# Three of four list groups searched in the first steps of the mixture, and GpSimd's work in pairs of quads

### Which function is being tuned?

```python
def _L0_ffn_ref(x, Wg, W1, b1, W2, b2):
    b, l, h = x.shape                             # 64, 252, 128
    e = Wg.shape[1]                               # 8
    k = min(max(int(l * C / e), 1), l)            # 63
    S = jax.nn.softmax(x @ Wg, axis=-1)
    St = jnp.swapaxes(S, 1, 2)
    G, I = jax.lax.top_k(St, k)
    ex = jnp.take_along_axis(x[:, None], I[..., None], axis=2)
    hmid = jax.nn.gelu(jnp.einsum('bekh,ehf->bekf', ex, W1) + b1[None, :, None, :], approximate=False)
    out = jnp.einsum('bekf,efh->bekh', hmid, W2) + b2[None, :, None, :]
    vals = G[..., None] * out
    new_x = jnp.zeros_like(x).at[jnp.arange(b)[:, None, None], I].add(vals)
    return new_x
...
h = h + _L0_attn_ref(_layernorm(h, axis=-1), L0_attn_W_proj, L0_attn_W_filt)
h = h + _L0_ffn_ref(_layernorm(h, axis=-1), L0_ffn_Wg, L0_ffn_W1, L0_ffn_b1, L0_ffn_W2, L0_ffn_b2)
```

### What was edited?

The lists and tables now live over both functions. Only group 0 (`EARLY = 1`) is searched in `attach_and_choose`, two rounds a turn; groups 1 to 3 are searched by VectorE in steps 0 to 6 of the mixture (3, 3, 4, 4, 4, 3 and 3 rounds), and their finds are turned and made into tables in steps 3, 5 and 7, in a PSUM bank that the output products also use. GpSimd makes the deviations of two quads with one set of four operations, and issues one gather of the first two mixture steps a turn, beginning at turn 23, instead of all sixteen at the end. The ring of logits' banks grows from 2 to 3, and that of the probabilities shrinks from 2 to 1; some lags of the pipeline change.

```diff
+QG = 8
+BG = 2 * QG
+NBG = NQ // QG
+ROUNDS = SLOTS // 8
+EARLY = 1
...
+def search_round(dve, ch, lists, g, r):
+
+    st, work, vals, ids, both_v, both_i = lists[:6]
+    left = st[:, g, :] if r == 0 else work[:, g % 2, :]
+    found = slice(8 * r, 8 * r + 8)
+    ch.link(dve.max(vals[:, g, found], left))
+    ch.link(dve.max_index(ids[:, g, found], vals[:, g, found], left))
+    if r < ROUNDS - 1:
+        ch.link(dve.match_replace(work[:, g % 2, :], vals[:, g, found], left, -1.0))
+        return None
+    ch.link(dve.memset(vals[:, g, TOPK:SLOTS], 0.0))
+    dve.tensor_copy(both_i[:, g % 2, :, :], ids[:, g, :].unsqueeze(1).to_broadcast([128, 2, SLOTS]))
+    return dve.tensor_copy(both_v[:, g % 2, :, :], vals[:, g, :].unsqueeze(1).to_broadcast([128, 2, SLOTS]))
+
+
+def take_picks(dve, ch, picks, lists, g, p_v, p_i):
+
+    slot_token, slot_gate, slot_row = picks
+    first_row, rowf = lists[6:]
+    cols = slice(g * BG * EP, (g + 1) * BG * EP)
+    for p in range(2):
+        lanes = slice(p * SLOTS, (p + 1) * SLOTS)
+        dve.tensor_copy(slot_gate[lanes, cols], p_v[lanes, :].rearrange("s (n p) -> s p n", p=2)[:, p, :])
+        m = dve.tensor_copy(slot_token[lanes, cols], p_i[lanes, :].rearrange("s (n p) -> s p n", p=2)[:, p, :])
+    ch.link(m)
+    ch.link(dve.tensor_tensor(rowf[:, cols], slot_token[:, cols], first_row[:, cols], ALU.add))
+    return dve.tensor_copy(slot_row[:, cols], rowf[:, cols])
...
+        def of_early(step):
+            def take(n):
+                if n % QG == QG - 1 and n // QG < EARLY:
+                    step(n // QG)
+            return take
...
-            turns(((7, of_group(turn_probs)), (8 + ROUNDS, of_group(turn_picks)), (0, back), (1, logits)))
+            turns(((0, back), (1, logits), (8, of_group(turn_probs)), (10 + ROUNDS // 2, of_early(turn_picks))))
...
-                act.wait_ge(rstd_done, n + 1)
+                act.wait_ge(rstd_done, n // 2 + 1)
...
-            turns(((3, copy_features), (1, normed), (5, of_group(exponent))))
+            turns(((3, copy_features), (1, normed), (6, of_group(exponent))))
...
             def rstd(n):
-                u = n % U
+
+                if n % 2 == 0:
+                    return
+                two = slice(n % U - 1, n % U + 1)
                 pool.wait_ge(var_done, n + 1)
                 since(pool, xn_ready, n - U + 1)
                 apart(pool)
...
-                pc.link(pool.tensor_tensor(out=lrs[:, u, :], in0=lve[:, u, :], in1=nhalf[:, :], op=ALU.pow))
...
+                pc.link(pool.tensor_tensor(out=lrs[:, two, :], in0=lve[:, two, :], in1=nhalf[:, :, :], op=ALU.pow))
...
-            turns(((0, rstd),))
-            pool.wait_ge(tables, 1)
...
+            def gather(m):
+
+                c, b = m // G, m % G
+                if m == 0:
+                    pool.wait_ge(tables, 1)
+                    pool.tensor_copy(rows[:, 0, :], slot_row[:, 0:G * EP]).then_inc(rows_copied, 1)
+                    pool.wait_ge(rows_copied, 1)
+                    for u in range(U):
+                        pool.wait_ge(xn_out[u], 16)
+                    apart(pool)
+                pool.indirect_dma_start(xs[:, c, b, :], None, xn_dram[0:G * L, :],
+                                        bass.IndirectOffsetOnAxis(ap=rows[:, 0, b * EP + c:b * EP + c + 1], axis=0)).then_inc(xs_in[c], 16)
+
+            def gathers(n):
+                if n < 2 * G:
+                    gather(n)
+
+            turns(((0, rstd), (QG + 11 + ROUNDS // 2, gathers)))
...
-            turns(((0, join), (4, keep_logits), (5, of_group(shift)), (6, of_group(share)), (7, of_group(keep_probs)))
-                  + tuple((8 + r, of_group(search(r))) for r in range(ROUNDS))
-                  + ((8 + ROUNDS, of_group(keep_picks)),))
...
+            turns(((0, join), (5, keep_logits), (6, of_group(shift)), (7, of_group(share)), (9, of_group(keep_probs)))
+                  + tuple((10 + r // 2, of_early(search(r))) for r in range(ROUNDS))
+                  + ((11 + ROUNDS // 2, of_early(keep_picks)),))
...
+        LATE = [(g, r) for g in range(EARLY, NBG) for r in range(ROUNDS)]
+        ROUNDS_AT = (0, 3, 6, 10, 14, 18, 21, len(LATE))
+        PICKS_AT = (3, 5, 7)
+        OUTS_BEHIND = {0: 1, 1: 2, 3: 3}
...
+            pool.wait_ge(tables, 1)
+            group(2, 0)
+            group(3, 1)
+            pool.wait_ge(tables, NBG - EARLY)
+            with pool.Fori(2, NGR // 2) as t:
...
             def out(q, i, p, c):
                 pe.wait_ge(y_done, i * (2 * EP) + 2 * EP)
                 pe.wait_ge(back_ready, q + 1)
+                if isinstance(q, int) and q in OUTS_BEHIND:
+                    pe.wait_ge(tables, OUTS_BEHIND[q])
...
+            def turn_picks(n):
+
+                pe.wait_ge(picked, n + 1)
+                since(pe, tables, n)
+                if n > 0:
+                    pe.wait_ge(h_added, PICKS_AT[n] - EP)
+                for r, of in enumerate((both_i, both_v)):
+                    m = pe.transpose(p_o[:, r * 128:(r + 1) * 128], of[:, (n + EARLY) % 2, :, :].rearrange("p c s -> p (c s)"), ident[:, :])
+                m.then_inc(picks_t, 1)
...
                     if not (first and c == 0):
                         down(s - 1, (c - 1) % EP)
+                    if isinstance(s, int) and s in PICKS_AT:
+                        turn_picks(PICKS_AT.index(s))
                     if not (last and c == EP - 1):
                         turn(s + 1, (c + 1) % EP)
...
+            def search(n):
+                g, r = LATE[n]
+                m = search_round(dve, Chain(dve, round_step, n, 3), lists, g, r)
+                if r == ROUNDS - 1:
+                    m.then_inc(picked, 1)
+
+            def keep_picks(n):
+                dve.wait_ge(picks_t, n + 1)
+                take_picks(dve, Chain(dve, table_step, n, 2), picks, lists, n + EARLY, p_o[:, 128:256], p_o[:, 0:128]).then_inc(tables, 1)
+                dve.wait_ge(tables, n + 1)
...
                     if not first:
                         places(s - EP, i - 1, c)
+                    if isinstance(s, int) and s in (5, 6):
+                        searches(s)
                     if not (first and c == 0):
                         keep_y(s - 1, i if c else i - 1, p if c else 1 - p, (c - 1) % EP)
+                    if isinstance(s, int) and s in PICKS_AT:
+                        keep_picks(PICKS_AT.index(s))
+                    if isinstance(s, int) and s < 5:
+                        searches(s)
+
+            def searches(s):
+                for n in range(ROUNDS_AT[s], ROUNDS_AT[s + 1]):
+                    search(n)
```

More of the change, by code:

```diff
@@ L581, in _, with attach_and_choose @@
                         m.then_inc(prod_done, 1)
-def attach_and_choose(nc, k, d, ident, h0_dram, att_dram, h, xn_dram, picks, weights0, first):
+def attach_and_choose(nc, k, d, ident, h0_dram, att_dram, h, xn_dram, picks, lists, weights0, first):
     ctx = ExitStack()
@@ L591, in attach_and_choose @@
         WL = 96
[L592 to L595, removed]
         G = 8
@@ L607, in attach_and_choose @@
         lbi = k.sb(ctx, "lbi_d", [HALF, U, QT])
-        nhalf = k.sb(ctx, "nhalf_d", [HALF, QT])
+        nhalf = k.sb(ctx, "nhalf_d", [HALF, 2, QT])
         s_tok = k.sb(ctx, "s_tok", [HALF, NBG, 2, BG, E])
         mx = k.sb(ctx, "mx", [HALF, 2, 2 * BG])
[L611 to L619, removed]
+        st, both_v, both_i, first_row = lists[0], lists[4], lists[5], lists[6]
+        slot_row = picks[2]
         rows, xs, xs_in = first
         p_x = [k.ps(ctx, f"p_xd{r}") for r in range(2)]
-        p_l = [k.ps(ctx, f"p_l{r}") for r in range(2)]
-        p_s = [k.ps(ctx, f"p_s{r}") for r in range(2)]
+        p_l = [k.ps(ctx, f"p_l{r}") for r in range(3)]
+        p_s = k.ps(ctx, "p_s")
         p_v = k.ps(ctx, "p_v")
@@ L722, in logits @@
                 pe.wait_ge(xt_copied, n + 1)
-                since(pe, log_copied, n - 1)
+                since(pe, log_copied, n - 2)
                 for j in range(QT):
-                    m = pe.matmul(p_l[n % 2][0:HALF, j * WL:(j + 1) * WL], xt[:, n % U, j * HALF:(j + 1) * HALF],
+                    m = pe.matmul(p_l[n % 3][0:HALF, j * WL:(j + 1) * WL], xt[:, n % U, j * HALF:(j + 1) * HALF],
                                   wg0[:, :], start=True, stop=True)
@@ L730, in turn_probs @@
                 pe.wait_ge(probs, g + 1)
-                since(pe, s_kept, g - 1)
+                since(pe, s_kept, g)
                 for half in range(2):
-                    m = pe.transpose(p_s[g % 2][:, half * HALF:(half + 1) * HALF],
+                    m = pe.transpose(p_s[:, half * HALF:(half + 1) * HALF],
                                      s_tok[:, g, half, :, :].rearrange("t b e -> t (b e)"), ident[0:HALF, 0:HALF])
@@ L769, in _ @@
             ch = Chain(pool, pool_step)
-            ch.link(pool.memset(nhalf[:, :], -0.5))
+            ch.link(pool.memset(nhalf[:, :, :], -0.5))
             def rstd(n):
-                u = n % U
```

(58 more changed lines are left out.)

### What does the profiler show before the change?

The page is one execution under the profiler, slowest core; times in us unless marked ns, Lnnn a source line. Parts: engine busy times, 40 slices in busy tenths (PEclk is TensorE's granted clock), DMA queues, the critical chain, the costliest instruction groups (busy, mean ns, idle before and its releaser), DMA issues. The chain is left out here.

```text
span 1696.8 us, 41503 instructions
## 1 busy us (share of the span) xinstructions
PE 1507.0 (89%) x13241; PEld 1204.8 (71%) x13242; DVE 964.0 (57%) x2813; ACT 768.5 (45%) x1558; POOL 750.1 (44%) x1134
## 2 busy tenths in 40 slices
PE   8679999996765799999999699999999964999999
PEld 5469999996654478777787555556556533999998
DVE  3766357535788245545455467777777762333333
ACT  7824331432743333323332256667667631444443
POOL 0324333433645677666666214555555563111111
PEclk9889999998755899999999899999999976999999
DMA  6620663366754211111110301111111112333333
GB/s 163 187 84 15 177 173 105 83 176 163 225 150 131 75 53 50 46 46 48 47 45 14 119 20 32 45 45 37 42 36 44 38 44 88 103 100 104 102 102 93
DMA packets 147702, 146.23 MB, mean 86 GB/s; under 512 B 40488, under 2 KB 133858, under 8 KB 147058
## 3 DMA queue, kind: packets, MB, share of 16 engines
q1 hardware_dynamic: 131954, 115.32, 23.2%
q0 software_dynamic: 15616, 29.20, 6.4%
HBM read 95.63 MB, written 48.81 MB: 85 GB/s over the span
## 5 line engine op out<-in xcount | busy, mean ns | idle before, releaser
L945 POOL DMA_INDIRECT xs_f<-xn_dram,rows x240 | 228.1, 950 | 114.1 <-issue 67.2
L1871 ACT ACTIVATE hid_i<-p_ui,b1e 128x256 f32<-128x256 f32 x280 | 117.6, 471 | 177.6 <-PE p_ui L1824 175.9
L1609 DVE TENSOR_TENSOR probs_g<-p_sc,decay 126x1008 f32<-126x1008 f32 x128 | 153.7, 1201 | 61.7 <-PE p_sc L1376 60.8
L1565 POOL DMA_INDIRECT xs_dram<-xs,idx x128 | 128.9, 1007 | 84.1 <-DVE idx L1677 44.5
L505 PE MATMUL p_c<-x_buf,toep 126*126 126x128 f32 x768 | 149.5, 276 | 8.7 <-POOL toep L541 3.3
L506 PE MATMUL p_c<-x_buf,toep 126*126 126x128 f32 x768 | 147.1, 273 | 0.0
L1070 ACT ACTIVATE hid<-p,b 128x512 f32<-128x512 f32 x128 | 88.0, 687 | 127.4 <-PE p L1001 126.4
L1835 PE MATMUL p_yi<-w,hid_i 128*128 x1120 | 138.0, 277 | 1.3 <-issue 0.8
L1824 PE MATMUL p_ui<-xt_i,w1e 128*128 128x256 f32 x560 | 134.4, 383 | 1.3 <-issue 1.3
L1835 PEld LDWEIGHTS p_yi<-w,hid_i 128*128 128x128 f32 x1120 | 130.5, 192 | 4.6 <-issue 4.0
L1012 PEld LDWEIGHTS p<-w,hid 128*64 128x64 f32 x2048 | 111.1, 137 | 23.6 <-ACT hid L1070 17.4
(11 more groups left out here) (243 smaller groups left out, 3046.4 us busy)
## 6 DMA issues: line engine op xcount, KB each, us to landing
toep<-filt_dram SPq DMA_DIRECT2D x192, 158.0 KB, 3.3
xs_i<-xs_dram SPq DMA_DIRECT2D x70, 128.0 KB, 2.0
h_i<-h_dram SPq DMA_DIRECT2D x70, 128.0 KB, 2.0
out<-res SPq DMA_DIRECT2D x70, 128.0 KB, 1.7
h_dram<-ht SPq DMA_DIRECT2D x32, 252.0 KB
xn_dram<-xn_d SPq DMA_DIRECT2D x32, 252.0 KB
h_dram<-h SPq DMA_DIRECT2D x32, 252.0 KB
patch<-in_x SPq DMA_DIRECT2D x64, 113.2 KB
```

Source lines behind the costliest of these rows:

```text
L945: pool.indirect_dma_start(xs[:, c % 2, b, :], None, xn_dram[:, :], bass.IndirectOffsetOnAxis(ap=rows[:, p, b * EP + c:b * EP + c + 1], axi ...
L1565: pool.indirect_dma_start(xs_dram[:, :], bass.IndirectOffsetOnAxis(ap=idx[:, w, j:j + 1], axis=0), xs[:, w, j * F:(j + 1) * F], None).then ...
L1609: dve.tensor_tensor(probs[:, n % 2, :, :].rearrange("t (r p) x -> t r (p x)", p=2), p_s[0:HALF, :, 0:2 * HALF], decay[:, :, :].rearrange(" ...
L1871: m = act.activation(hid[:, u, c, :], p_u[u][c // 2][:, c % 2 * RB:(c % 2 + 1) * RB], ACT.Relu, bias=b1e[:, u, c:c + 1])
```

### How fast was the old version?

| | us |
|---|---|
| median of 3 runs | 1697.53 (1697.43 to 1697.91) |
| the profiled execution | 1698.63 |
| its span in the trace | 1696.8 |
| TensorE busy in the span | 1507.0 (89%) |
| VectorE busy | 964.0 (57%) |
| ScalarE busy | 768.5 (45%) |
| GpSimd busy | 750.1 (44%) |

### What happened to the run time?

Change in run time: +0.37%.

The changed kernel takes 1702.22 us, the median of 6 runs (1700.83 to 1708.5), against 1697.38 us before: a recorded ratio of 1.0037, 95% interval 1.0024 to 1.0051 (the two medians alone are 4.8 us apart, a ratio of 1.0029). It is 0.3 to 0.4% slower, where 1680.5 us was forecast.

A forecast was written before the change was run, and what follows sets the result against it. VectorE was taken to pace the first stage and TensorE to be the limit in the mixture after the stalls. 31 us gained less 14 us of stalls made 17 us, so 1680.5 us, range 1669 to 1692; faster 0.92.

The forecast's parts named there:

- 31 us won in the first stage: Stage before the mixture: last join 13 us earlier, and another 18 us from a shorter tail behind it.
- 14 us lost in the mixture: First mixture: TensorE's stalls of 4 us in step 4, 8 in step 5, 2 around step 7.
- VectorE sets the pace: First stage: VectorE limits it, a quad taking 2.8 us before the searches join in.
- the 90 of the sum: First stage: last join after 27 x 2.8 + 14 = 90 us, 13 us earlier than before.
- the strongest way to a slower time: First stage paced by loads and ScalarE, 12 us won; mixture stalls 21 us; about 1706 us; slower had 0.04.
- The tail: Behind the last join: softmax and turning the probabilities, about 16 us in place of 34; gathers end with it.
- The 6.67 us: Mixture steps 0 to 3: VectorE waits 6.67 us a step for TensorE, so three or four search rounds nearly fit.

### Why was the prediction wrong?

The forecast was 1680.5 us, 17 us faster: 31 us won in the first stage and 14 us lost in the mixture. The changed kernel took 1702.22 us against 1697.38: by the recorded ratio of 1.0037 it is about 6 us slower, by the medians 4.8. In what follows to turn means to transpose, a turn is one step of the pipeline over the quads, and a join is VectorE's addition that forms a quad's rows.

**The main cause.** In the first stage only 5.5 us were won instead of 31 (145.6 to 140.1 us), while the mixture lost 12.6 us (392.2 to 404.8). The 24 search rounds did leave VectorE, whose work in the stage fell from 122.0 to 86.7 us, but the change also put TensorE's turning of the probabilities behind the rows and logits of the newest quads, and had GpSimd hand on deviations in pairs. VectorE works in program order, so it stood at the copy of the turned probabilities until its own latest joins had passed GpSimd, ScalarE and TensorE: 25.9 us in four waits, against 8.1 before; all its waits in the stage grew from 16.9 to 49.5 us. With both of these parts undone and the searches still moved, the stage takes 118.1 us and the kernel 1683.95 us, a ratio of 0.9912 (0.9884 to 0.9939) to the kernel before. So the two parts cost 22.0 us of the stage, and they turned a gain of about 15 us into a loss.

**The step that failed: "VectorE sets the pace", so its removed work is time won.** I took the pace of 2.8 us a quad from the stretch before any search and added 14 us for the first group's search; that put the last join 90 us behind the first of the 27 later ones, 13 us earlier than before. It came 114.5 us behind it. Counted from the beginning of the stage it started after 122 us, 11 us later than before (111). VectorE did not set the pace: it was idle for 53 of the stage's 140 us, before for 24 of 146. The sum counted work and left out the new order: which quad's rows TensorE has to have seen before VectorE gets what it waits for. The diff showed it: the turning of the probabilities was moved from the head of TensorE's turn behind the newest rows and logits. The trace shows what that means: the first group's probabilities were finished at 461.1 us and turned at 472.1 us. That it was this step and not the count of work is shown by the kernel with both parts undone: there the last join comes 91.2 us behind the first of the later ones, for the 90 of the sum.

The Trainium skill's page "PSUM — Partial Sum Buffer", section "Engine vs sequencer instructions", says that the queues of ScalarE, VectorE and GpSimd are strictly first in, first out, and that matrix products start and complete in program order. This trace agrees: the two turnings started at 472.1 us, 11 us after their input was finished, behind the logits at 470.9 us.

**Order and pairs overlap.** With the turning alone put back to the head of the turn the kernel took 1689.75 us (ratio 0.9944), with the deviations alone made one quad at a time 1690.67 us (0.9944): each undoes about 15 us of the stage, both together 22. Part of the difference to 30 went to the gathers of the mixture's first rows: with both parts undone they end last, and TensorE waits 4.57 us at the end of the stage, against 0.78 with the whole change; the rest I take for an overlap of the two causes, which no run measured apart. As to the turning, two of the four waits for the turned probabilities, 7.26 and 8.19 us, lie ahead of the last join; together they are 15.4 us, about what putting it back won. The other two, 9.67 and 0.78 us, lie behind it, where the chain from the last join through three engines runs on meanwhile. The pairs do save work: one power of 8 columns takes 1.72 us against 2 x 1.07 for two of 4. But GpSimd already stood idle for 46 us of the stage, waiting for the statistics, and 70 us with the pairs; the saving bought nothing here, and the first quad of a pair waited for the second.

**Neither the loads nor ScalarE were the limit.** That they or ScalarE pace the stage was named as the strongest way to a slower time. VectorE's waits for the loads were 9.6 us with the change and 9.1 us in the run with both parts undone, which is 22 us faster in the stage; ScalarE was busy for 67.5 and 68.9 us of the stage in the two, half of it. The strongest way named gave 1706 us, near the outcome, but by the wrong cause in the first stage, with 12 us won there for 5.5, and with 21 us of stalls in the mixture, which lost 12.6: that it came near is luck.

**The tail and the mixture were near.** From the start of the last join to TensorE's first turn in the mixture I had 16 us; it is 18.0 (538.9 to 556.9), against 34.6 before, and the gathers did end within it, as expected (the last was issued at 552.8 us). The loss in the mixture I had at 14 us; it is 12.6. The waits were smaller than estimated, 1.67, 5.85 and 0.97 us in steps 4, 5 and 7 for 4, 8 and 2, but behind the longest one TensorE's granted clock fell from 1.00 to 0.50, and the output products took 6.68 in place of 3.7 us, 3.0 us that the sum didn't have. The 6.67 us that I read as VectorE's wait in each of steps 0 to 3 stand in two of these steps, and in the last of them it was 4.04; no harm came of it, since TensorE waited for VectorE nowhere ahead of step 4. With the 24 rounds left out of the mixture, no such wait was over 1.02 us, the clock stayed at 1.00, and the mixture took 395.5 us.

With both parts undone, what is left of the change, above all the moved searches, gives -27.6 us in the first stage and +11.5 in the mixture, -16 together, close to the -17 of the prediction; its ratio of 0.9912 makes it -15. What remains open is how much of the 22 us is the place of the turning in TensorE's turn and how much its being one turn later, since the edit put back both.

### What carries over to other kernels?

When engines run a software pipeline in program order, taking work from the busiest one wins its full time only if nothing that it waits for stands behind newer work on another engine; read for each wait what its releaser has to finish first, and put the turning of old results ahead of the newest ones. Making two items at once on an engine that already stands idle saved nothing here and delayed the first of the two. Work moved into another engine's idle time is paid where the slots are too short: here 36 us of searching cost 9.3 us in the mixture, a third of it by the clock.

### What did the runs show of the hardware?

A single wait of TensorE of 5.85 us in a stretch with the clock at 1.00 was followed by a granted clock of 0.50 from 622.6 to 627.0 us, and by 6.68 us for 32 products that otherwise take 3.7 us. Shorter waits went either way. Ahead of the same products one step earlier, 1.67 us (the whole change) and 1.87 us (deviations made one quad at a time) were followed by 3.79 us. With the turning alone put back, 1.71 us were followed by 5.44 us:

```profile
586.72 5.44 PE L1062 MATMUL p_of<-y_f,back 128*126 128x128 f32 x32 [1.71 <-DVE y_f L1153]
```

```profile
586.70:589.00 2.30, 2.28 (x11) 2.29 (x12) 2.16 (x8) 0.00 (x0) 1.69 (x3) 0.54 0.23 57
```

With both parts undone 1.86 us were followed by 5.44 us too. So the length of the wait alone doesn't tell whether the clock falls, and a wait of under 2 us was followed by 1.7 us of slower products.

A power on GpSimd took 1.07 us for 126x4 and 1.72 us for 126x8, so that doubling the columns cost 0.65 us. GpSimd issued the indirect gathers one behind the other at 1.25 us each (0.94 us and 0.30 to the next).
